# A gate on unnormalised rows in fp32, with six of ten tiles routed inside the row loop

**Trace summary.** One profiled execution on the slowest core, in us unless ns is written; L12 is line 12 of the kernel. 1 busy time (PEld: TensorE's weight loads), 2 busy tenths in 40 slices (PEclk: granted clock), 3 DMA queues, 4 the chain that ended last, 5 costly groups with the idle time before them and its releaser, 6 DMA issues.

```text
span 348.7 us, 6098 instructions
## 1 busy us (share of the span) xinstructions
PE 287.6 (82%) x2207; PEld 177.9 (51%) x2207; DVE 231.8 (66%) x477; ACT 165.6 (47%) x409; POOL 48.8 (14%) x52
## 2 busy tenths in 40 slices
PE   0599998999789779988697999999973139999990
PEld 0445545666445438444343555565543138778760
DVE  3999576688778862655636645458677615887882
ACT  2322366777444543577676964231113035666530
POOL 0020000000000001111212100000000142676532
PEclk9999999999999999999989999999995558999997
DMA  8751031111000330011321053109310043344410
GB/s 263 256 156 31 0 120 62 61 62 60 2 0 3 120 120 4 0 61 62 93 87 62 24 182 98 60 15 326 140 64 2 2 126 88 106 155 148 140 60 0
DMA packets 17309, 29.84 MB, mean 86 GB/s; under 512 B 3627, under 2 KB 8107, under 8 KB 17152
## 3 DMA queue, kind: packets, MB, share of 16 engines
q1 hardware_dynamic: 13232, 20.93, 18.2%
q0 software_dynamic: 2800, 7.31, 7.0%
q10 hardware_dynamic: 1248, 1.21, 1.3%
HBM read 24.24 MB, written 7.09 MB: 90 GB/s over the span
## 4 chain that ended last, share of the span: by engine, by line
PE 49%; DVE 28%; ACT 15%; issue 3%; DMA 2%; POOL 1%; ACTq 0%; DVEq 0%; POOLq 0%
PE ps L364 11%; PE ps L366 11%; PE ps L365 11%; PE ps L494 7%; ACT qf L764 7%; DVE zone L940 6%; DVE zone L1012 4%; ACT zone L668 4%; PE ps L620 2%; PE ps L413 2%; DVE small L899 2%; DVE two L925 2%; DVE small L1086 2%; DVE one L1199 2%; DVE small L1040 2%
## 5 line engine op out<-in xcount | busy, mean ns | idle before, releaser
L364 PE MATMUL ps<-zone 128*128 128x512 f16 (+2 forms) x168 | 62.8, 374 | 0.3 <-DVE two L935 0.3
L365 PE MATMUL ps<-zone 128*128 128x512 f16 (+2 forms) x168 | 62.6, 372 | 0.0
L366 PE MATMUL ps<-zone 128*128 128x512 f16 (+2 forms) x168 | 62.5, 372 | 0.0
L940 DVE SCALAR_TENSOR_TENSOR zone<-stage,zone 128x1024 f16<-128x1024 f32 x26 | 31.8, 1224 | 27.6 <-ACT zone L668 27.3
L494 PE MATMUL ps<-one,two 128*128 128x420 f16 (+1 forms) x240 | 45.6, 349 | 1.6 <-DVE one L1154 1.6
L1012 DVE TENSOR_TENSOR zone<-csh,zone 128x1024 f16<-128x1024 f16 (+1 forms) x60 | 35.9, 646 | 0.0
L764 ACT ACTIVATE qf<-qf,small 128x64 f32<-128x64 f32 x80 | 26.7, 335 | 19.0 <-DVE small L1086 19.0
L494 PEld LDWEIGHTS ps<-one,two 128*128 128x128 f16 x240 | 23.9, 100 | 21.3 <-issue 2.0
L335 POOL TENSOR_TENSOR qf<-qf,small 128x512 f32<-128x512 f32 x10 | 11.1, 1114 | 158.1 <-DVE small L1091 158.1
L341 POOL DMA_INDIRECT two<-token_rows,small x17 | 17.6, 1038 | 91.4 <-DVE small L1301 81.8
L668 ACT ACTIVATE zone<-stage 128x1024 f16<-128x1024 f32 x26 | 27.3, 1051 | 1.4 <-DMA stage<-w 1.4
(11 more groups left out here) (176 smaller groups left out, 584.1 us busy)
## 6 DMA issues: line engine op xcount, KB each, us to landing
stage<-w SPq DMA_DIRECT2D x16, 512.0 KB, 4.0
token_rows<-X SPq DMA_DIRECT2D x5, 512.0 KB, 4.9
stage<-g SPq DMA_DIRECT2D x4, 512.0 KB, 4.9
one<-b2f SPq DMA_DIRECT2D x1, 2048.0 KB, 8.6
X<-x SPq DMA_DIRECT2D x1, 1024.0 KB
stage<-wk SPq DMA_DIRECT2D x2, 512.0 KB, 5.5
stage<-wv SPq DMA_DIRECT2D x2, 512.0 KB, 3.8
stage<-wq SPq DMA_DIRECT2D x2, 512.0 KB, 3.6
```

Of the source, the lines that this page charges most:

```text
L364: pe.matmul(o, lhs[0], rhs[0], start=start, stop=False)
L365: pe.matmul(o, lhs[0], rhs[1], start=False, stop=False)
L366: return pe.matmul(o, lhs[1], rhs[0], start=False, stop=stop)
L940: dve.scalar_tensor_tensor(LOADS[i][2], staged(i), WS, LOADS[i][1], ALU.mult, ALU.subtract).then_inc(w_lo, 1)
```

**Starting point.**

| | before |
|---|---|
| time, median of 3 | 350.09 us (349.79 to 353.26) |
| the profiled execution | 350.54 us, span 348.7 us |
| busy in the span: PE, DVE, ACT, POOL | 82%, 66%, 47%, 14% |
| 242 to 250 us (row loop): PE, DVE busy of 8 us, granted clock | 7.83, 5.59, 1.00 |
| 250 to 258 us (row loop): the same | 7.83, 5.59, 1.00 |
| 258 to 266 us: the same | 4.04, 5.66, 0.81 |
| 266 to 275 us: the same, of 9 us | 1.86, 7.04, 0.50 |
| 275 to 283 us: the same, of 8 us | 0.44, 1.74, 0.50 |
| first gather begins | 277.38 us |

**Computes.**

```
xn = layernorm(x)
x = x + gnn(xn, edges) + linear_attention(xn)
xf = layernorm(x)                          # 1250 rows of 512
logits = xf @ Wg + bg                      # 8 experts
idx, sc = top_1(softmax(logits))
for e in range(8):
    h = relu(xf @ W1[e] + b1[e]) @ W2[e] + b2[e]
    out = where(idx == e, h, out)
x = x + out * sc
```

**Modification.** The gate multiplies the rows of X as they are, transposed and copied in fp32, by weights whose column means have been taken off; the logits are then scaled by each row's inverse deviation. The rows are routed in two groups, tiles 0 to 5 inside the row loop (transposes, gates, one-hots, first part of the ranking, position compares) and tiles 6 to 9 behind it. Tile and position are split by adding and subtracting a large constant instead of integer shifts; the token number enters the position compare as its second operand. Pad rows are routed like the others. The write of the three columns waits for the reciprocal, which now stands behind the last position compare. The new and changed code follows; most removed lines, which the kernel above shows, are left out.

```diff
+ROUND = float(3 * 2 ** 22)
+GR = ((0, 6), (6, T))
...
-    f[:, C_TOK:C_TOK + T] = np.arange(T)[None, :] * P + p[:, None]
+    f[:, C_TOK:C_TOK + T] = np.arange(T)[None, :] * P + p[:, None] - EMPTY
...
+    h[:, H_TILE:H_TILE + ET] = np.arange(ET) * P
+    h[:, H_HALF:H_HALF + NE] = HALF / P
+    h[:, H_MINUS:H_ALL] = -HALF / P
...
             sp.wait_ge(cols_ok, 2)
-            sp.wait_ge(g_step, 12)
+            sp.wait_ge(prob_ok, 1)
             sp.dma_start(dram_rows[:, :, D:ROW], X[:, :, D:ROW]).then_inc(cols_out, 16)
...
+            pe.wait_ge(wg_lo, 1)
+            for k in range(K4):
+                for s in range(2):
+                    mm = pe.matmul(ps[:, AB + 1, 0:NE], onesh, wgs[:, k, s, :], start=(k == 0 and s == 0), stop=(k == K4 - 1 and s == 1))
+            mm.then_inc(wg_sum, 1)
...
                 layer(range(K4 - 1))
+                if t >= 5:
+                    turn_2(t - 1)
                 for p in range(K4):
                     o = ps[:, 5 + t % 2, p * P:(p + 1) * P]
                     lhs = [qt[h][:, p, t * P:(t + 1) * P] for h in range(2)]
...
                     pe.matmul(o, lhs[1], ctxt[0][:, p, :], start=False, stop=False, skip_group_check=True)
                 layer([K4 - 1]).then_inc(l_done, 1)
...
             def turn_2(t):
-                pe.wait_ge(xf_ok, t + 1)
-                pe.wait_ge(tr_free, T_F + t - 1)
+                pe.wait_ge(l_free, t + 1)
+                if t >= 2:
+                    pe.wait_ge(g_copy, t - 1)
                 for k in range(K4):
-                    mm = pe.transpose(ps[:, TB + t % 2, k * P:(k + 1) * P], qf[:, t % 2, k * P:(k + 1) * P], ident)
+                    mm = pe.transpose(ps[:, TB + t % 2, k * P:(k + 1) * P], X[:, t, k * P:(k + 1) * P], ident)
                 mm.then_inc(tr_done, 1)
             def gate(t):
-                pe.wait_ge(tr_free, T_F + t + 1)
+                pe.wait_ge(g_copy, t + 1)
                 for k in range(K4):
-                    for s in range(2):
-                        mm = pe.matmul(ps[:, AB + 1, t * 2 * NE:(t + 1) * 2 * NE], xft[t % 2][s][:, k, :],
-                                       wgs[:, k, :, :].rearrange("p s e -> p (s e)"), start=(k == 0 and s == 0), stop=(k == K4 - 1 and s == 1))
+                    mm = pe.matmul(ps[:, AB + 1 if t < GR[0][1] else PB, t * NE:(t + 1) * NE], xg[t % 2][:, k, :], wgc[:, k, :], start=(k == 0), stop=(k == K4 - 1))
                 mm.then_inc(gate_done, 1)
...
+            rk_o = ps[:, AB, 0:T * NE]
+            ne_o = ps[:, PB + 3, 0:NE]
+            def rank(g):
+                a, b = GR[g]
+                pe.wait_ge(hot_ok, g + 1)
+                def add(o, lhs, rhs, start=False):
+                    return pe.matmul(o, lhs, rhs, start=start, stop=(g == 1), skip_group_check=True)
+                if g == 0:
+                    add(rk_o, onesh, csh[:, H_MINUS:H_MINUS + 1].to_broadcast([P, T * NE]), start=True)
+                add(rk_o[:, a * NE:b * NE], csh[:, H_TRI:H_TRI + P], ohh[:, a:b, :].rearrange("p t e -> p (t e)"))
+                for back in range(1, b - a):
+                    add(rk_o[:, (a + back) * NE:b * NE], onesh, ohh[:, a:b - back, :].rearrange("p t e -> p (t e)"))
+                if g == 0:
+                    for t in range(a, b):
+                        add(rk_o[:, b * NE:T * NE].rearrange("p (t e) -> p t e", e=NE), onesh,
+                            ohh[:, t:t + 1, :].to_broadcast([P, T - b, NE]))
+                    add(ne_o, onesh, csh[:, H_HALF:H_HALF + NE], start=True)
+                for t in range(a, b):
+                    mm = add(ne_o, onesh, ohh[:, t, :])
+                mm.then_inc(rank_done, 1)
+            pe.wait_ge(wgc_ok, 1)
+            for t in range(T):
+                rows_2(t)
+                if t < K4:
+                    agg(2 * K4 + t)
+                if t == 3:
+                    turn_2(0)
+                    turn_2(1)
+                elif t == 4:
+                    gate(0)
+                    turn_2(2)
+                    gate(1)
+                    turn_2(3)
+                elif t == 5:
+                    gate(2)
+                    gate(3)
+                    gate(4)
+                elif t > 5:
+                    gate(t - 1)
+                if t == 8:
+                    rank(0)
             turn_2(T - 1)
...
             gate(T - 1)
...
+            rank(1)
+            pe.wait_ge(tile_ok, 1)
             for t in range(T):
...
+                if t == 0:
+                    pe.wait_ge(low_ok, GR[0][1])
+                if t >= GR[1][0]:
+                    pe.wait_ge(low_ok, t + 1)
+                mm = pe.matmul(ps[:, PB, 0:ET], slot_low[:, t, :], slot_tile[:, t, :], start=(t == 0), stop=(t == T - 1))
             mm.then_inc(inv_done, 1)
...
             pe.wait_ge(texp_ok, 1)
             held = [pe.alloc_register(f"expert_of_tile_{j}") for j in range(ET)]
-            for j in range(ET):
-                pe.reg_load(held[j], texp[0:1, j:j + 1])
+            def experts_of(js):
+                for j in js:
+                    pe.reg_load(held[j], texp[0:1, j:j + 1])
+                return [pe.snap(held[j], min_val=0, max_val=NE - 1) for j in js]
+            experts = experts_of(range(8))
             turn_f(0, 0)
+            experts += experts_of(range(8, 12))
             turn_f(1, 1)
             pe.wait_ge(w_lo, W_ALL)
...
             layer1(0, 0, experts[0])
+            experts += experts_of(range(12, ET))
             for j in range(ET):
                 if j + 2 < ET:
                     turn_f(j + 2, j % 2)
...
                 i += 1
             act.preload_act_table(ACT.Sqrt)
...
+            def copied(t):
+                act.wait_ge(tr_done, T_F + t + 1)
+                if t < 2:
+                    act.wait_ge(a_done, KB)
+                else:
+                    act.wait_ge(gate_done, t - 1)
+                act.activation(xg[t % 2], ps[:, TB + t % 2, :].rearrange("p (k n) -> p k n", k=K4), ACT.Copy).then_inc(g_copy, 1)
+            def root_2(g):
+                a, b = GR[g]
                 act.wait_ge(l2_var, g + 1)
...
+                act.activation(sd[:, a:b], vpe[:, a:b], ACT.Sqrt).then_inc(l2_sd, 1)
+            for t in range(K4):
+                a_relu(2 * K4 + t)
+                if i < W_ALL:
+                    w_part(i)
+                    i += 1
+            while i < W_ALL:
+                w_part(i)
+                i += 1
+            for t in range(5):
+                copied(t)
+            root_2(0)
             act.preload_act_table(ACT.Exp)
...
+            copied(5)
+            copied(6)
+            act.wait_ge(g_le, 1)
+            act.activation(le[:, 0:GR[0][1], :], le[:, 0:GR[0][1], :], ACT.Exp).then_inc(g_exp, 1)
+            act.preload_act_table(ACT.Sqrt)
+            copied(7)
+            copied(8)
+            root_2(1)
+            copied(9)
+            act.preload_act_table(ACT.Exp)
+            act.wait_ge(g_le, 2)
+            for t in range(*GR[1]):
+                e = act.activation(le[:, t, :], le[:, t, :], ACT.Exp, accum_out=lsum[:, t:t + 1])
+                e.then_inc(g_exp, 1)
...
+            dve.wait_ge(wg_sum, 1)
+            dve.scalar_tensor_tensor(wgc, ps[:, AB + 1, 0:NE].unsqueeze(1).to_broadcast([P, K4, NE]), -1 / (WS * D), wgf,
+                                     ALU.mult, ALU.add).then_inc(wgc_ok, 1)
...
             def rows_2(t):
                 dve.wait_ge(l_done, t + 1)
                 dve.scalar_tensor_tensor(X[:, t, 0:D], ps[:, 5 + t % 2, :], HS, X[:, t, 0:D], ALU.mult, ALU.add).then_inc(l_free, 1)
...
+                dve.wait_ge(l_free, t + 1)
+                dve.bn_stats(stats[:, t, :], X[:, t, 0:D]).then_inc(l2_stat, 1)
+                dve.wait_ge(l2_stat, 2 * t + 1)
+                dve.bn_aggr(mv[:, t, :], stats[:, t, :]).then_inc(l2_stat, 1)
+                if t == GR[0][1] - 1 or t == T - 1:
+                    a, b = GR[0 if t < T - 1 else 1]
+                    dve.wait_ge(l2_stat, 2 * t + 2)
+                    dve.tensor_scalar(vpe[:, a:b], mv[:, a:b, 1], EPS, None, ALU.add).then_inc(l2_var, 1)
+            def inverse_2(g):
+                inverse(range(*GR[g]), g, l2_inv, l2_var, l2_sd, X[:, :, D + 1])
+            def route(g):
+                a, b = GR[g]
+                n = b - a
+                bge = [P, n, NE]
+                l = lg[:, a:b, :]
+                dve.wait_ge(gate_done, b)
+                step(dve.tensor_tensor(l, ps[:, AB + 1 if g == 0 else PB, a * NE:b * NE].rearrange("p (t e) -> p t e", t=n),
+                                       X[:, a:b, D + 1:D + 2].to_broadcast(bge), ALU.mult))
+                settled()
+                step(dve.tensor_tensor(l, l, bc[:, R_BG:R_BG + NE].unsqueeze(1).to_broadcast(bge), ALU.add))
+                settled()
+                step(dve.tensor_reduce(lmax[:, a:b], l, AX.X, ALU.max))
+                settled()
+                peak = lmax[:, a:b].unsqueeze(2).to_broadcast(bge)
```

(221 more changed lines are left out.)

**Effect.** Slower: a run takes 1.4% more time than it did.

| | before | after |
|---|---|---|
| time, median | 351.12 us (349.79 to 353.26, 4 runs) | 356.03 us (354.25 to 357.59, 4 runs) |
| ratio to before, 95% interval | | 1.014 (1.0099 to 1.018) |
| the profiled execution | 350.54 us, span 348.7 us | 357.59 us, span 355.8 us |

The change made the kernel 1.4% slower. The next table cuts each profiled execution at three marks: the start of the transposes of tiles 0 and 1, the end of the last 512-column product of the row loop, and the start of the first gather.

A forecast was written before the change was run, and what follows sets the result against it. TensorE was taken to bound the row loop, then a chain of small dependent instructions up to the first gather. Tail 6.9 us less, loop some 6.3 more, net gain 0.6 to 1: 349.2 us, range 345.5 to 352.0.

The forecast's parts named there:

- the price of the fp32 gate: Row loop on TensorE: 0.3 to 0.55 us per fp32 gate, nine instead of four, 2 to 4 us more.
- its sum for the loop: Row loop: transposes, gates, ranking and TensorE's wait together some 6.3 us, ending the last product that much later.
- The second step that failed: Gather and expert layers, behind the first gather: the prediction gave no term for this stage.
- Transposes of three more tiles in the loop: Row loop: nine transposed tiles instead of six before the last product, 0.55 us each, 1.7 us more.
- Ranking six tiles: Row loop: ranking the tiles routed ahead adds about 0.6 us.
- TensorE's wait for the copy of tile 7 behind a table load: Row loop: ScalarE's copy stands behind the exponential and a 1.28 us table load; TensorE waits 1.3 us.
- The tail: Last product to first gather: about 12.8 us instead of 19.7, 6.9 us less.
- The steps up to the column write: Tail, behind the last product: remaining steps at 0.2 to 0.25 us each, 8.3 us until the write's issue.
- from the write's issue to the gather: End of the tail: the 15 KB column write starts behind the reciprocal, its 4.1 us to landing lying bare.

**Why the prediction was wrong.**

The prediction was 349.2 us, 0.9 less than the kernel before and in effect no change; measured were 356.03 us after 351.12.

The main cause is the price of the fp32 gate on an engine that was already full. TensorE bounded the row loop before the change, with 7.83 of 8 us busy at full clock. The change put eight fp32 gates ahead of the loop's last product, where four fp16 gates had stood. An fp32 gate of four products took 0.79 us in the chain of waits, three in a row 2.60, one that had waited 1.06, and the eight together 6.8 us; the four fp16 gates had taken 0.77. With the gates' operands rounded to fp16 (the low halves left out) and all else as in the change, the kernel took 351.06 us, 1.000 (0.9963 to 1.0037) of the time before, and its loop 4.5 us less; the rest of what the gates gave back went into longer waits for ScalarE's copies.

The step that failed first is that price. The prediction put an fp32 gate at 0.3 to 0.55 us, "like four fp32 transposes", and so the gates at 2 to 4 us more (its own figures give 1.6 to 3.8, and its sum for the loop, 6.3 us, holds about 2.7). They cost 6.0 more in the loop: 3.3 above that 2.7, and so most of the 3.7 us by which the loop outgrew its forecast.
The second step that failed is that nothing was summed behind the first gather. That stage took 72.3 us after 71.3. The change spreads TensorE's 17 register loads, five of them behind the first expert tile's first layer. They held TensorE for 1.17 us while its clock was at half. In a kernel with fp16 gates and no table loads between the copies, putting all loads up front again took the wait out of the chain and the time from 348.51 to 345.69 us. In the changed kernel the same wait stands in the chain; undoing it there alone was not tried. Why the gain was more than the wait is not shown.

The other terms, one by one:
- Transposes of three more tiles in the loop, priced at 1.7 us: 1.2 us in the chain. Ranking six tiles, 0.6: 0.51.
- TensorE's wait for the copy of tile 7 behind a table load, 1.3 us: 1.14, and right in its mechanism. Not in the sum was the half clock in the loop's last tile. That tile, with the transposes inside it, took 5.4 us, where tile 7 had taken 3.7 at full clock. With no table load between the copies the changed kernel took 354.2 us, 1.8 less.
- The tail, 12.8 us instead of 19.7: it took 14.0. The steps up to the column write took 9.4 us where 8.3 were estimated; from the write's issue to the gather it was 4.6, as reckoned. The write does lie bare: the token list was there 4 us ahead of the gather.

So the loop grew by 10.0 us where 6.3 were forecast, and the tail gave 5.7 where 6.9 were.

**What to carry to other kernels.**

Before work is moved ahead of a dependent chain, ask which engine is full there: here VectorE was relieved by the fp32 gate and TensorE paid for it. Price an operation in a new data type by a row of the same operation, or leave the range wide; a transpose is no measure of a product. Five register loads that held TensorE for 1.17 us, in a stretch where its clock was at half, cost 2.5 to 2.8 us here, so loads of registers belong in a wait that is there anyway.

**What the runs showed of the hardware.**

- Return of the clock behind the first gather, counted from the start of the first tile's first layer: in the four kernels in which register loads held TensorE for 1.17 to 1.19 us after that layer, the clock was back only after 7 to 8 us. Without the hold it was back after 2 us in one kernel and after some 4 us in two, one of them the kernel before. In the changed kernel with the column write earlier it was back after 1.9 us, ahead of an idle time of 1.51 us, and stayed. Whether the hold delays the clock is open.
- Fall of the clock: it fell to half some 2.0 us after a wait of 1.14 us in the loop and some 1.3 us after one of 1.84, and did not fall in the loop where the table loads were gone. But in the changed kernel with the earlier column write it stayed at 1.00 behind a wait of 1.13 us, and was at half from 250 to 252 us where TensorE had been busy throughout. Whether the wait makes it fall is open.
- A write of 15 KB in 1280 pieces took 3.7 to 4.1 us to land in the eight traces; writes of 512 KB in whole rows, issued from 258 us on, took 3.1 to 3.6 us.
